# Eight consecutive keys per partition, and the ones under the keys written before the gathers

### What does this kernel compute?

```python
h = (U * s @ Vt)[x]                                   # x: 2 x 2048 tokens, U: 25000 x 64, Vt: 64 x 256
n = layernorm(h)
q, k, v = relu(n @ Wq.T + bq), relu(keys @ Wk.T + bk), relu(values @ Wv.T + bv)   # keys, values: 1024 x 256
a = softmax(q_h @ k_h.T / 4) @ v_h                    # 16 heads of 16, softmax over the 1024 keys
h = h + a + n                                         # heads put together in the reference's own order
n = layernorm(h)
e = argmax(softmax(n @ wg))                           # 8 experts, 512 places each, in order of the tokens
h = h + gate * (n @ W[e].T + b[e])                    # nothing is added for a token without a place
```

### What does the change do?

The view of `keys` and of `values` in DRAM goes from `(n p)` to `(p n)`. Before, partition p got the rows p, 128 + p, 256 + p and so on, eight pieces of 1 KB. After, it gets the rows 8p to 8p + 7, which are 8 KB in a row. Tile n then holds the keys 8p + n. The bytes moved are the same, and keys and values get the same order. On GpSimd the memset of 128 x 4096 float32 moves from behind the 16 gathers to a place ahead of the wait for the token numbers.

```diff
-            sp.dma_start(keys_in, keys.rearrange("o (n p) h -> p (o n) h", p=P)).then_inc(sm["keys_loaded"], 16)
+            sp.dma_start(keys_in, keys.rearrange("o (p n) h -> p (o n) h", p=P)).then_inc(sm["keys_loaded"], 16)
             sp.wait_ge(sm["slot_ready"], SLOT["T0"] + 1)
-            sp.dma_start(values_in, values.rearrange("o (n p) h -> p (o n) h", p=P)).then_inc(sm["values_loaded"], 16)
+            sp.dma_start(values_in, values.rearrange("o (p n) h -> p (o n) h", p=P)).then_inc(sm["values_loaded"], 16)
...
+            half = NH // 2 * T // 2
+            pool.memset(kst32[:, half:2 * half], ONE_ONE).then_inc(sm["kones_set"], 1)
             pool.wait_ge(sm["idx_loaded"], 16)
             gather(0, range(J))
             gather(1, range(J))
-            half = NH // 2 * T // 2
-            pool.memset(kst32[:, half:2 * half], ONE_ONE).then_inc(sm["kones_set"], 1)
             pool.wait_ge(sm["c_loaded"], 80)
```

### Where does the old version spend its time?

The page is one execution under the profiler, slowest core; times in us unless marked ns, Lnnn a source line. Parts: engine busy times, 40 slices in busy tenths (PEclk is TensorE's granted clock), DMA queues, the critical chain, the costliest instruction groups (busy, mean ns, idle before and its releaser), DMA issues.

```text
span 951.9 us, 15600 instructions
## 1 busy us (share of the span) xinstructions
PE 801.6 (84%) x5810; PEld 305.2 (32%) x5810; DVE 781.8 (82%) x1527; ACT 613.6 (64%) x786; POOL 224.6 (24%) x290
## 2 busy tenths in 40 slices
PE   4577999999998999999999999999999839452871
PEld 2343222333322322223222222223222215452661
DVE  3557989999989988889999999999999588651452
ACT  3451768888888888787888888887877814031220
POOL 6221612222111302233111000000000363433363
PEclk9777999999999999999999999999999958555796
DMA  5310215111111112222211101011026792874581
GB/s 153 112 62 28 95 28 201 61 59 57 46 62 40 62 41 95 73 95 79 90 34 31 40 19 48 31 36 41 18 68 94 104 172 84 222 239 144 202 274 48
DMA packets 58858, 82.98 MB, mean 87 GB/s; under 512 B 13749, under 2 KB 42422, under 8 KB 58784
## 3 DMA queue, kind: packets, MB, share of 16 engines
q1 hardware_dynamic: 48768, 58.66, 22.9%
q0 software_dynamic: 7424, 21.88, 6.4%
q10 hardware_dynamic: 2592, 1.45, 0.5%
HBM read 40.15 MB, written 41.75 MB: 86 GB/s over the span
## 4 chain that ended last, share of the span: by engine, by line
PE 66%; DVE 11%; ACT 6%; DMA 5%; issue 4%; POOL 3%; SPq 2%; POOLq 0%; DVEq 0%; ACTq 0%
PE ps L786 23%; PE ps L776 20%; PE ps L764 15%; DVE mx L1243 3%; ACT pay_area L977 2%; ACT probs_area L1040 2%; DMA res_area<-in_L_ffn_b 1%; PE ps L860 1%; PE ps L923 1%; POOL out_h L614 1%; PE ps L700 1%; DMA probs_area<-in_L_attn_keys 1%; PE ps L661 1%; PE ps L681 1%; DVE stats L1323 1%
## 5 line engine op out<-in xcount | busy, mean ns | idle before, releaser
L1243 DVE TENSOR_REDUCE mx<-ps 128x1 f32<-128x512 f32 x1024 | 639.5, 682 | 39.7 <-PE ps L764 38.4
L1040 ACT ACTIVATE probs_area<-ps 128x1024 f32<-128x1024 f32 x512 | 498.0, 1028 | 146.1 <-PE ps L776 146.0
L776 PE MATMUL ps<-qst,kst 64*128 64x512 bf16 x2048 | 269.7, 380 | 13.8 <-ACT early L993 7.5
L786 PE MATMUL ps<-probs_area,vaug 128*32 128x512 f32 x2048 | 274.4, 608 | 1.3 <-ACT acc L1048 0.7
L764 PE MATMUL ps<-kst,qst 64*128 64x512 bf16 x1024 | 229.9, 389 | 15.5 <-DVE mx L1243 13.1
L764 PEld LDWEIGHTS ps<-kst,qst 64*128 64x128 bf16 x1024 | 71.9, 93 | 299.6 <-DVE mx L1243 213.7
L531 POOL CAST mpc<-nmx 128x16 bf16<-128x16 f32 x32 | 6.2, 194 | 559.1 <-DVE nmx L1250 559.1
L776 PEld LDWEIGHTS ps<-qst,kst 64*128 64x128 bf16 x2048 | 95.8, 95 | 120.5 <-ACT probs_area L1040 22.5
L786 PEld LDWEIGHTS ps<-probs_area,vaug 128*32 128x32 f32 x2048 | 40.4, 108 | 66.2 <-issue 63.7
L614 POOL DMA_INDIRECT out_h<-res_area,oidx x32 | 31.7, 991 | 35.8 <-DVEq L1444 26.7
L923 PE MATMUL ps<-res_area,vaug 128*128 128x256 f32 x128 | 32.7, 413 | 5.9 <-ACT vaug L1117 5.9
(11 more groups left out here) (168 smaller groups left out, 529.1 us busy)
## 6 DMA issues: line engine op xcount, KB each, us to landing
qst<-q_dram SPq DMA_DIRECT2D x192, 64.0 KB, 2.3
xd_dram<-pay_area POOLq DMA_DIRECT2D x16, 514.0 KB, 4.1
a_dram<-acc SPq DMA_DIRECT2D x16, 512.0 KB, 2.8
q_dram<-early SPq DMA_DIRECT2D x21, 256.0 KB, 2.2
pay_area<-xd_dram SPq DMA_DIRECT2D x4, 1028.0 KB, 5.6
probs_area<-xd_dram SPq DMA_DIRECT2D x4, 1028.0 KB, 7.7
early<-a_dram SPq DMA_DIRECT2D x32, 128.0 KB, 6.0
kst<-k_dram SPq DMA_DIRECT2D x12, 256.0 KB, 3.9
```

The costliest lines, as they stand in the source:

```text
L776: mm = pe.matmul(ps[:, b0 + a, :], kst[p0:p0 + 64, r, hj, t * P:(t + 1) * P], qst[p0:p0 + 64, i % 4, r, j, :], start=(r == 0), stop=(r == 1))
L786: mm = pe.matmul(ps[32 * j:32 * j + 32, PV_BANK, :], vaug[:, hg, (t * HG + j) * 32:(t * HG + j) * 32 + 32], probs[:, 2 * (t % RING) + j // ...
L1040: act.activation(probs[:, 2 * (t % RING) + j, :], src, ACT.Exp, scale=SCALE).then_inc(sm["slot_done"], 1)
L1243: dve.tensor_reduce(mx[:, m % 2, col, half:half + 1], ps[:, MAX_BANK + u % NMAX, :], AX.X, ALU.max).then_inc(sm["max_done"], 1)
```

### How long did it take before?

| | |
|---|---|
| median of 3 runs | 951.78 us (951.23 to 1004.05) |
| profiled execution | 953.61 us |
| its span | 951.9 us |
| PE busy | 801.6 us (84%) |
| DVE busy | 781.8 us (82%) |
| ACT busy | 613.6 us (64%) |
| POOL busy | 224.6 us (24%) |
| DMA | 82.98 MB, mean 87 GB/s |

### Faster or slower?

The edit saved 0.62% of the run time.

| | before | after |
|---|---|---|
| median | 951.19 us (8 runs, 949.83 to 1004.05) | 946.41 us (8 runs, 943.57 to 949.48) |
| ratio | | 0.9938, 95% interval 0.9919 to 0.9957 |
| profiled execution | 953.61 us, span 951.9 us | 945.82 us, span 944.1 us |
| PE busy | 801.6 us | 800.4 us |
| DVE busy | 781.8 us | 777.6 us |

The kernel is faster by about 0.6%, 5.9 us by the ratio (4.1 to 7.7). One run of before, 1004.05 us, is a slow one; the ratio compares fast runs alone. DVE's busy time fell by 4.2 us, and the stage of the change shows where. First the chain of waits after, which answers to the earlier trace rows (start us, us, what).

A forecast was written before the change was run, and what follows sets the result against it. The prologue was taken as bound by latency, the blocks behind it by TensorE and VectorE. The terms 4.4 + 2.5 - 1.4, about 5.5 us won, gave 946.3 us, with a range of 943 to 951.5.

The forecast's parts named there:

- The main cause: Prologue, VectorE's scales: L1170, 4.55 us, is held off by GpSimd's memset; moving that wins the chain about 4.4 us.
- larger pieces save 2.5 us of the load: Keys' load in the prologue: its 9.42 us hold more than transfer, so 8 KB pieces instead of 1 KB save 2.5 us.
- 1.4 us lost to late gathers: Prologue: the memset ahead delays the gathers by about 1 us; T1 and K0 take 1 to 1.5 us back at R0.
- The feared hold-up between memsets of the two engines: Start of the prologue: GpSimd's memset and VectorE's own hold each other up, delaying the gathers by 2.5 us.
- the blocks behind pass the lead on: Blocks behind the prologue, bound by TensorE and VectorE: they pass the gain of about 5.5 us on to the end.

### Why was the prediction right, though two of its terms were not?

The time fell from 951.19 to 946.41 us; 946.3 was forecast, as 4.4 us won at a VectorE step that stood beside the memset, 2.5 us won by larger pieces, and 1.4 us lost to gathers that start later.

**The main cause, as forecast.** In the kernel before, GpSimd's memset of 128 x 4096 float32 ran from 24.25 to 27.78 us, while VectorE had to work out the layer norm's scales of the first tokens, on which the first queries and all behind them wait. One step of 128 x 4 elements (L1170) took 4.55 us until the memset was out of the way; for the next tokens it took 0.17 us. With the memset at 1.50 us it takes 0.17 us. The memset moved alone, with the old layout, gave 945.77 us, ratio 0.9934 (0.9907 to 0.9961); moved later instead, behind the scalings, it gave 945.9 us, ratio 0.9947 (0.9925 to 0.9969); moved to where it met another step of the same chain (L1191, 3.87 instead of 0.74 us), it gave 950.38 us, ratio 0.9982 (0.9959 to 1.0006). So the gain is the overlap with VectorE's chain, not the early memset.

The step did not begin beside the memset. It began at 23.64 us, 0.61 us ahead of it, inside the last gather, and ended at 28.19 us, 0.45 us into the GpSimd operation behind the memset (timeline of POOL before):

```profile
23.30 0.95 POOL L479 DMA_INDIRECT pay_area<-in_L_tok_U,idx  x1 [0.30 <-issue]
...
27.74 0.92 POOL L488 TENSOR_SCALAR bvn<-bvn 128x256 f32<-128x256 f32 x1
```

With the memset alone moved, a step that began inside a gather was let go when that gather ended, at 23.93 us (timelines of DVE and POOL):

```profile
23.56 0.37 DVE L1169 TENSOR_SCALAR vvar<-ssq 128x4 f32<-128x4 f32 x1 [2.14 <-ACT pay_area L977]
...
22.98 0.95 POOL L479 DMA_INDIRECT pay_area<-in_L_tok_U,idx  x1 [0.31 <-issue]
```

By these times the gather caught L1170 and the memset, which followed without a gap, kept it. That is read from the rows; no run took the gathers away.

The Trainium skill, page "SBUF — State Buffer", section "Who interferes with whom", says that VectorE and GpSimd share one pair of SBUF ports, that an operation such as VectorE's `tensor_scalar`, `copy` or `cast` in its fast mode needs that pair, and that whoever comes second is blocked fully. The traces agree on which steps are held: `tensor_scalar` 4.55 us, and, with the memset behind the scalings, a cast 2.62 instead of 0.69 us. The same section says that a VectorE instruction with two inputs in SBUF is not held by a GpSimd operation that only writes; with the memset behind the scalings, at 27.43 us, the `tensor_tensor` at 27.61 us took its usual 1.22 us.

**What became of the 4.4 us.** The step itself won 4.38 us. Of that, 0.42 us went back where two later small steps waited for 0.17 and 0.25 us, and 0.37 us because L1170 began at 24.01 instead of 23.64 us although the keys had landed 0.28 us earlier: in the execution profiled after, TensorE's steps between took longer (the product of the first rows with Vt, L681, 1.45 instead of 1.15 us), for no reason that the profile shows. So the transposes of the first scaled rows (R0) began 3.54 us earlier. The prediction did not count TensorE's clock, which gave 1.0 us more in these two profiles: R0 and the first queries' product (Q0) ran at a granted clock of 0.50 before (0.69 and 2.09 us), and first at 1.00 after the change (0.44 and 1.33 us). In all four profiles in which the memset held up VectorE's chain, R0 and Q0 ran at 0.50. In the three others Q0's stretch had 0.8 (the whole change), 1.0 (the memset alone, ahead of the gathers) and 0.5 (the memset behind the scalings), so whether it is the stall that lowers the clock stays open.

**The term that failed: larger pieces save 2.5 us of the load.** The values, of the same size as the keys, landed in 5.8 us, and I took that as a sign that the keys' 9.42 us held a cost per piece. The load took 9.14 us with pieces of 8 KB, 0.28 us less, and 9.20 us with the layout changed alone. What it does hold is seen in the windows of the two kernels: from:to, length, busy time of each engine, then the granted clock, the DMA share and GB/s of all transfers. Before:

```profile
5.00:6.00 1.00, 0.37 (x2) 0.00 (x0) 1.00 (x1) 0.99 (x2) 0.69 (x2) 1.00 0.15 3
...
10.00:11.00 1.00, 0.00 (x0) 0.00 (x0) 0.01 (x1) 0.00 (x0) 0.69 (x2) 1.00 1.07 359
```

After:

```profile
5.00:6.00 1.00, 0.30 (x2) 0.00 (x0) 1.00 (x1) 0.99 (x2) 0.82 (x2) 1.00 0.09 1
...
9.00:10.00 1.00, 0.00 (x0) 0.00 (x0) 0.15 (x2) 0.00 (x0) 0.84 (x1) 1.00 0.94 391
```

The load was issued at 3.86 us. In both kernels next to nothing moves from 5 to 6 us, and the best microsecond behind that moves at 359 GB/s before and 391 after. The pieces of 1 KB already ran near the rate of the larger ones, so these had little to give. The values' load did get shorter, 5.0 and 5.1 us in the two profiles with pieces of 8 KB against 5.8 to 6.2 us in the five with 1 KB, but nothing on the chain waits for it. The Trainium skill, page "DMA: Bandwidth & Descriptors", section "Specifications", puts the smallest transfer for full rate at 512 B; by it 1 KB was enough. The best microseconds agree with that to 9%, though the values' load still gained 0.7 us or more. Why nothing moves at first was not tried. The layout's own effect on the time is not settled to better than its interval (ratio 0.9975, 0.9948 to 1.0001), but its trace shows no step of the prologue's chain moved by more than 0.3 us.

**The term that wasn't there: 1.4 us lost to late gathers.** The gathers did move, by 0.94 us. But since the keys came hardly earlier, the transposes of the gathered rows ran at 16.72 us, 7.56 us after the fourth gather was issued at 9.16 us; in neither profile does TensorE wait for a gather. The feared hold-up between memsets of the two engines wasn't there either: VectorE's took 1.76 and 3.47 us in both kernels.

So 2.5 - 1.4, or 1.1 us of the sum, came from two terms that weren't there as they were meant. The lead of 4.36 us that the profiles show at 87 us is nearly the first term alone: 0.8 us of it was lost on the way to R0, and 1.0 us came with the clock. That the forecast came within 0.1 us of the median is luck; the measured gain, 5.9 us by the ratio, is known to 4.1 to 7.7 us. That the blocks behind pass the lead on held: from the first to the last of the 32 blocks it took 650.7 to 651.5 us in the six profiles after the change or of experiments, whatever lead entered them.

### What carries over to other kernels?

Look for a VectorE step of a few elements that takes microseconds: beside it, on GpSimd's timeline, there may stand a long memset. Its place matters as the place where it meets nothing on the chain, and later can be as good as earlier (945.9 us, ratio 0.9947, and 945.77 us, ratio 0.9934, here). The wait can begin ahead of the memset: here the step began 0.61 us earlier, inside a gather that the memset followed without a gap. A load's time to landing says nothing of its piece size until the rate in its windows is read: at 359 GB/s in its best microsecond, the keys' load had little left to win from larger pieces.

### What did the runs show of the hardware that was not expected?

- A VectorE step that waits for GpSimd gets no turn between GpSimd instructions that follow without a gap: with the memset in its old place but cut into eight, the step took 4.58 us, from 23.79 us, inside the last gather, through all eight and 0.44 us into the operation behind. The section of the skill's page named above (the Trainium skill, "SBUF — State Buffer") speaks of the length of one instruction; here the wait was longer than that, and the measurement decides.
- Memsets of the two engines run side by side: 3.50 us on GpSimd from 1.50 us, while VectorE's from 1.44 and 4.01 us kept their 1.76 and 3.47 us.
- It works the other way round too. After the change GpSimd's last constant, a `tensor_scalar` of 128 x 8 elements, fell beside VectorE's subtraction of two SBUF tensors (27.68 us, 1.21 us long) and took 1.29 instead of 0.20 us. Nothing waited for it.
